# Edge attention, first groups: group 1 prepared in front of group 0's units, with group 0's linear term in other banks

**Profile.** One profiled execution on the slowest core, in us unless ns is written; L12 is line 12 of the kernel. 1 busy time (PEld: TensorE's weight loads), 2 busy tenths in 40 slices (PEclk: granted clock), 3 DMA queues, 4 the chain that ended last, 5 costly groups with the idle time before them and its releaser, 6 DMA issues. The chain is left out here.

```text
span 2075.4 us, 33849 instructions
## 1 busy us (share of the span) xinstructions
PE 1971.8 (95%) x12438; PEld 1633.7 (79%) x12438; DVE 1251.7 (60%) x2629; ACT 1000.3 (48%) x1675; POOL 223.8 (11%) x202
## 2 busy tenths in 40 slices
PE   6998999999999999999999789999999899898998
PEld 6997888888899999888888445757566588686898
DVE  7453665544455545655653656575665488887786
ACT  2553654333334434322332455462745246575996
POOL 1000000001111011011011161010100011100110
PEclk9999999999999999999999899999999999998999
DMA  3101001000100000101002321421414031001232
GB/s 117 52 30 41 0 0 41 0 0 0 40 1 0 0 0 0 31 1 41 41 0 81 112 82 62 134 92 60 136 32 154 6 117 63 31 0 51 77 107 92
DMA packets 81486, 99.92 MB, mean 48 GB/s; under 512 B 7408, under 2 KB 73584, under 8 KB 79088
## 3 DMA queue, kind: packets, MB, share of 16 engines
q1 hardware_dynamic: 81392, 98.65, 14.5%
HBM read 61.78 MB, written 33.55 MB: 46 GB/s over the span
## 5 line engine op out<-in xcount | busy, mean ns | idle before, releaser
L683 ACT ACTIVATE b_gate<-b_pG,b_bias 128x512 f32<-128x512 f32 (+1 forms) x504 | 304.2, 633 | 357.4 <-PE b_pG L55 356.7
L53 PE MATMUL b_pG<-b_xshi,b_whi 128*128 128x512 f32 (+1 forms) x1008 | 367.7, 365 | 6.7 <-DVE b_xslo L740 5.8
L54 PE MATMUL b_pG<-b_xslo,b_whi 128*128 128x512 f32 (+1 forms) x1008 | 366.9, 364 | 0.0
L55 PE MATMUL b_pG<-b_xshi,b_wlo 128*128 128x512 f32 (+1 forms) x1008 | 366.8, 364 | 0.0
L736 DVE CAST b_xshi<-HT 128x512 fp32r<-128x512 f32 (+3 forms) x144 | 59.6, 455 | 268.0 <-PE b_pG L55 267.9
L53 PEld LDWEIGHTS b_pG<-b_xshi,b_whi 128*128 128x128 f32 x1008 | 189.7, 188 | 34.0 <-DVE b_xslo L740 6.0
L54 PEld LDWEIGHTS b_pG<-b_xslo,b_whi 128*128 128x128 f32 x1008 | 189.8, 188 | 25.7
L55 PEld LDWEIGHTS b_pG<-b_xshi,b_wlo 128*128 128x128 f32 x1008 | 189.7, 188 | 25.6
L54 PE MATMUL b_pG<-b_hslo,b_whi 128*128 128x512 f32 (+1 forms) x576 | 205.1, 356 | 0.0
L55 PE MATMUL b_pG<-b_hshi,b_wlo 128*128 128x512 f32 (+1 forms) x576 | 205.1, 356 | 0.0
L53 PE MATMUL b_pG<-b_hshi,b_whi 128*128 128x512 f32 (+1 forms) x576 | 205.1, 356 | 0.0
(11 more groups left out here) (356 smaller groups left out, 3969.6 us busy)
## 6 DMA issues: line engine op xcount, KB each, us to landing
a_xt<-in_x SPq DMA_DIRECT2D x16, 512.0 KB, 5.5
h_scratch<-HT SPq DMA_DIRECT2D x4, 2048.0 KB, 7.6
l_x<-in_x SPq DMA_DIRECT2D x16, 512.0 KB, 3.9
l_w<-h_scratch SPq DMA_DIRECT2D x16, 512.0 KB, 5.0
x_scratch<-l_x SPq DMA_DIRECT2D x16, 512.0 KB, 3.1
c_x<-x_scratch SPq DMA_DIRECT2D x32, 256.0 KB, 3.7
x_scratch<-c_x SPq DMA_DIRECT2D x32, 256.0 KB, 2.9
l_x<-x_scratch SPq DMA_DIRECT2D x16, 512.0 KB, 3.8
```

The costliest lines, as they stand in the source:

```text
L53: nc.tensor.matmul(out, w_hi, x_hi, start=first, stop=False)
L54: nc.tensor.matmul(out, w_hi, x_lo, start=False, stop=False)
L55: return nc.tensor.matmul(out, w_lo, x_hi, start=False, stop=last)
L683: nc.scalar.activation(gate[s][:, g, 0:plan.n], pG[s][:, g, 0:plan.n], SIG[g], bias=bias[:, plan.p - 1, 2 * g + s:2 * g + s + 1])\
```

**Timings so far.**

| quantity | value |
|---|---|
| median of 3 runs | 2077.61 us (2077.38 to 2078.06) |
| the profiled execution's own time | 2076.97 us |
| its span | 2075.4 us |
| TensorE busy | 1971.8 us (95%) |
| VectorE busy | 1251.7 us (60%) |
| ScalarE busy | 1000.3 us (48%) |
| GpSimd busy | 223.8 us (11%) |
| mean granted clock of TensorE | 0.982 |

**Reference program.**

```python
h = jnp.maximum(_layernorm(x, axis=-1), 0.0)
Xq = (H @ W_lin.T).reshape(bt, n, h, dh)
Xv = (H @ W_val.T).reshape(bt, n, h, dh)
Qs, Kt = Xq[:, src], Xq[:, dst]
e = jnp.einsum('behd,hd->beh', jax.nn.leaky_relu(Qs + Kt, LRELU_SLOPE), a)
e = e + jnp.log(A0[src, dst] + EPS)[None, :, None]
# softmax of e over the edges of each source node, then
Y = jax.ops.segment_sum(attn[..., None] * Vt, src, num_segments=n)
return Y @ W_out.T
```

**Modification.** Group 0's linear term is held in `pZ[1]` in place of `pT`. `turn_back` of group 1 waits for the first sum with x and not for a linear term, and is placed before group 0 is turned; group 1's `turn`, `linear` and `turn_linear` are placed between group 0's projections. Group 0's units then follow the order of the later groups (group 2 turned back at unit 0, turned at unit 5, its linear term at units 6 and 7). On VectorE the one-hot columns and the edge cuts move into group 0's units 2 and 6. In the diff `@@` lines are cut to the engine.

```diff
+        def lin_bank(m, part):
+
+            return (pT if m else pZ[1])[:, part, :]
...
@@ tensor @@
                 def turn_back(q, m):
 
                     pe.wait_ge(landed[m % 2], 32 * (NJ // 2 * q + m // 2 + 1))
-                    wait(pe, sem["lin_done"], NJ * q + m)
+                    if m == 1:
+                        pe.wait_ge(sem["x1_done"], 1)
+                    else:
+                        wait(pe, sem["lin_done"], NJ * q + m)
...
                     for i in range(GG):
                         gather(q, m, i)
-                        if m == 0:
-                            if i == 0:
-                                turn(q, 1)
-                            if i == 1:
-                                linear(q, 1)
-                        elif n < end:
+                        if n < end:
                             if i == 5:
                                 turn(q, n)
...
-                        if m == 0:
-                            if i == 2:
-                                turn_linear(q, 1)
-                            if i == 3:
-                                turn_back(q, 2)
-                            if i == GG - 1:
-                                turn(q, 2)
-                        elif n < end:
+                        if n < end:
                             if i == 0:
                                 turn_back(q, n)
...
                 turn_back(0, 0)
                 sort_rows()
                 scale_row()
+                turn_back(0, 1)
                 turn_rows()
                 choose()
+                pe.wait_ge(sem["x1_done"], 2)
                 turn(0, 0)
                 weigh()
+                pe.wait_ge(tables.rows, COLS_KEPT)
                 linear(0, 0)
                 project(0, 0, 0)
+                turn(0, 1)
                 turn_linear(0, 0)
                 pe.wait_ge(tables.made, HAT)
                 project(0, 0, 1)
-                turn_back(0, 1)
+                linear(0, 1)
                 project(0, 0, 2)
                 project(0, 0, 3)
+                turn_linear(0, 1)
                 pe.wait_ge(tables.made, WEIGHT)
-                pe.wait_ge(tables.rows, COLS_KEPT)
                 group(0, 0)
-                linear(0, 2)
                 score(0, 0, GG // 2 - 1)
-                turn_linear(0, 2)
@@ scalar: order ahead of group 0's units @@
                 hi_halves(0, 0)
+                copy_linear(0, 0)
+                split_hi(0, 0, 0)
+                hi_halves(0, 1)
+                split_hi(0, 0, 1)
                 act.wait_ge(tables.made, WEIGHT)
                 nc.scalar.activation(tab["log_w"][:, :], weight, ACT.Ln)
-                copy_linear(0, 0)
-                for t in range(GT):
-                    split_hi(0, 0, t)
+                copy_linear(0, 1)
+                split_hi(0, 0, 2)
+                split_hi(0, 0, 3)
                 group(0, 0)
@@ vector: group 0's units @@
-                        if m and n < end and i == 3:
+                        if n < end and i == 3:
                             normalise(q, n)
                         if m + 1 < end and i % 2:
                             split_lo(q, m + 1, i // 2)
-                        if m == 0:
-                            for at, part in ((3, add_x), (4, measure), (4, moments), (6, normalise), (7, lo_halves), (7, split_lin)):
-                                if i == at:
-                                    part(q, 2)
-                        elif n < end:
+                        if m == 0 and i == 2:
+                            one_hot_columns()
+                        if m == 0 and i == 6:
+                            edge_cuts()
+                        if n < end:
                             for at, part in ((0, add_x), (0, measure), (1, moments)):
...
@@ vector: order ahead of group 0's units; edge_cuts is the last four lines of edge_rows, now on their own @@
                 moments(0, 0)
+                add_x(0, 1)
                 one_hot_rows()
                 normalise(0, 0)
+                measure(0, 1)
+                moments(0, 1)
                 edge_rows()
                 lo_halves(0, 0)
+                normalise(0, 1)
                 edge_weight()
                 split_lo(0, 0, 0)
                 split_lin(0, 0)
+                lo_halves(0, 1)
                 split_lo(0, 0, 1)
-                add_x(0, 1)
                 split_lo(0, 0, 2)
-                measure(0, 1)
-                moments(0, 1)
                 split_lo(0, 0, 3)
-                normalise(0, 1)
-                one_hot_columns()
+                split_lin(0, 1)
                 group(0, 0)
```

More of the change, by code:

```diff
@@ L1137, in linear @@
                     pe.wait_ge(sem["h_lo"], G + 1)
-                    strips = [pT[s * SLOTS:(s + 1) * SLOTS, 0, :] for s in range(2 * KD)]
+                    strips = [lin_bank(m, 0)[s * SLOTS:(s + 1) * SLOTS, :] for s in range(2 * KD)]
                     for i, rows in enumerate((hT_hi[m % 2], hT_lo[m % 2])):
@@ L1146, in turn_linear @@
                     for t in range(GT):
-                        last = nc.tensor.matmul(pT[:, 1, HEADS * t:HEADS * (t + 1)], lin_row[:, t * P:(t + 1) * P], tab["strip"][:, :],
+                        last = nc.tensor.matmul(lin_bank(m, 1)[:, HEADS * t:HEADS * (t + 1)], lin_row[:, t * P:(t + 1) * P], tab["strip"][:, :],
                                                 start=True, stop=True)
@@ L1372, in copy_linear @@
                     act.wait_ge(sem["lin_mm"], NJ * q + m + 1)
-                    nc.scalar.activation(lin_row, pT[:, 0, :], ACT.Copy).then_inc(sem["lin_row"], 1)
+                    nc.scalar.activation(lin_row, lin_bank(m, 0), ACT.Copy).then_inc(sem["lin_row"], 1)
                 def split_hi(q, m, t):
@@ L1415, in group @@
                             split_hi(q, m + 1, i // 2)
-                        if m == 0 and i == GG - 1:
-                            hi_halves(q, 2)
-                            copy_linear(q, 2)
                 def body(q, last=False):
@@ L1507, in split_lin @@
                         wait(dve, sem["moved"], 32 * q)
-                    part = pT[:, 1, 0:GT * HEADS].rearrange("p (t k h) -> p k t h", t=GT, k=KD)
+                    part = lin_bank(m, 1)[:, 0:GT * HEADS].rearrange("p (t k h) -> p k t h", t=GT, k=KD)
                     rows = lin_cols(lin, m // NJ)
@@ L1698, in edge_rows, with edge_cuts @@
                                            in1=pE[:, 0:NODES], op0=ALU.mult, op1=ALU.mult).then_inc(tables.made, 1)
+                def edge_cuts():
                     V.memset(tab["cut"][:, 0:1], 0.0)
```

**Estimate beforehand.** It took the kernel around the change to be bound by neither engine alone but by a chain not yet filled. Minus 10.5 plus 3 gave about 7.5 to 8 us saved: 2069.8 us, range 2065.8 to 2074.0.

**Effect.** Change in run time: -0.38%.

The changed kernel takes 2069.29 us in the median of seven runs (2067.88 to 2070.56); the kernel before took 2077.38 in the seven runs beside them (2075.08 to 2078.06). The ratio is 0.9962, 95% interval 0.9953 to 0.9971: 8 us, between 6.0 and 9.8. The profiled execution took 2067.97 us, its span 2066.4.

The account below looks back on a forecast made before the run.

Parts of the forecast that it names:

- The two waits of TensorE for group 1 behind the first unit: Between group 0's first unit and group 1's units: waits of 5.92 and 1.61 us would go, 7.5 us saved.
- about 1 us of slow matmuls: After each gap in group 0's units: removing the waits would also save about 1 us on slow matmuls.
- The wait for group 2 at the end of group 0's units: Most of the 2.46 us for group 2's low halves would go, perhaps 2 us, its preparation beginning at unit 0.
- The front, 1 to 2 us of new delay and about 1 of waits: Before the first unit: group 1's sum and statistics delay TensorE 1 to 2 us; moved work waits about 1 us.
- the moved work: Group 1's turn, linear term and turned rows, about 1 us each, go to the front, counted as moved, not added.
- Nothing later can absorb it: From group 1 on: TensorE's order is unchanged, so the 7.5 to 8 us saved would stay saved.
- the cuts and the one-hot columns together at 1 us: In group 0, where VectorE also prepares group 2: they can delay group 2's turn by 1 us.
- The strongest way to the other side: At unit 5 TensorE waits 5.9 us for group 2, the front grows 5 us, clock lower: about 2079 us.

**Why the prediction was right, and the step that missed.**

The forecast was 2069.8 us (2065.8 to 2074.0); the kernel took 2069.29, a ratio of 0.9962 (0.9953 to 0.9971) to the kernel before.

**The main cause** is that group 1's preparation no longer stands between group 0's units. In the kernel before TensorE stood still for 5.92 and 1.61 us there, and its granted clock was 0.85 over the 34.8 us from group 0's first unit to group 1's. With group 1 alone in front, group 2 at its old place and the edge cuts out of the way in group 3's, that stretch is 22.37 us at a clock of 1.00; the front (from the first transposes to group 0's first unit) is 5.5 us longer; the net is 6.95 us in the trace, and the kernel takes 2069.3 us where the kernel before took 2075.8 on the same chip. That run keeps group 0's linear term in its new banks and the one-hot columns in group 0's units; the old order with only these or the cuts moved was not run.

**The two waits of TensorE for group 1 behind the first unit, 7.5 us forecast, and about 1 us of slow matmuls:** right in the waits, low in the clock. With group 1 in front the stretch lost 12.4 us (34.80 to 22.37). Of these, 7.1 are idle time of TensorE (10.8 to 3.7), 2.7 are matrix work that only moved, and 2.7 are the work that stayed and ran faster (busy 24.01 to 18.64 us, less the moved 2.7).

**The wait for group 2 at the end of group 0's units, 2 us more:** right. Group 2's earlier start takes 22.37 us to 20.31, 2.06 us.

**The front, 1 to 2 us of new delay and about 1 of waits, beside the moved work:** right in size (2.6 us), half right in cause. The front grew by 5.3 us, of which 2.7 are the moved work (turn 0.88, linear term 1.00, turned rows 0.80). The forecast had it from group 1's sum on VectorE delaying group 0's own chain. That gave 1.1 us: TensorE's idle time in front rose from 3.8 to 4.9 us, and its longest wait there is 1.98 us for a VectorE instruction that now stands behind group 1's statistics. The other 1.5 us are the clock, which the forecast did not have; that the size came out is luck. Behind that idle time the granted clock was 0.58 for 4.1 us in the changed kernel, where the kernel before showed 1.00 at the same work (group 0's linear term and first projection, 4.1 us there and 2.5 before). Busy time by stretch, with the granted clock third from the end; first the changed kernel, then the kernel before:

```profile
1153.10:1157.60 4.50, 2.19 (x10) 1.17 (x11) 4.42 (x15) 1.02 (x1) 2.43 (x2) 1.00 0.40 121
1157.60:1161.70 4.10, 4.09 (x15) 1.96 (x16) 1.83 (x3) 0.60 (x1) 1.07 (x1) 0.58 0.79 251
```
```profile
1153.20:1157.50 4.30, 2.30 (x11) 1.15 (x10) 4.23 (x9) 2.08 (x2) 0.86 (x1) 1.00 0.17 26
1157.50:1160.50 3.00, 2.42 (x14) 1.39 (x15) 1.04 (x2) 1.45 (x3) 0.00 (x0) 1.00 0.85 312
```

These are the two levels of TensorE's clock, 2.4 GHz at 1.00 and, at 0.58, mostly 1.2 GHz.

**"Nothing later can absorb it", since TensorE's order from group 1 on is unchanged:** wrong, and this is the step that missed. The stretch from group 1's first unit to the next turn grew from 9.88 us to 12.00 and handed back 2.1 us. TensorE's order from group 1 on was indeed the same, but a copy by VectorE on which it waits was not at the same time. The change moved the edge cuts from a quiet place into group 0's unit 6, where GpSimd makes pairs in instructions of 3.6 us. There the two cuts took 6.12 us in place of 1.11, the copy of the linear term queued behind them, and TensorE waited 2.05 us for it. With the cuts moved to group 3 that stretch fell from 12.00 us to 9.74 and the kernel took 2065.9 us; with GpSimd's pairs moved instead and the cuts left, 9.82 us and 2066.4. The forecast had priced the cuts and the one-hot columns together at 1 us, about their length in a quiet place, and on group 2's turn, which stands ahead of the cuts and waited 0.33 us.

This is one lock, and the Trainium skill states it: by the page "SBUF — State Buffer", section "Who interferes with whom", a VectorE instruction with two SBUF inputs, or one in a 2-port mode, and a GpSimd instruction that reads SBUF exclude each other; of the 2-port modes it says "Whoever issues first gets the shared pair for the whole instruction". The trace agrees: the cuts end 0.6 and 0.3 us behind the ends of the pair instructions that ran when they started, and the pair instruction that starts while the first cut still runs takes 4.07 us in place of 3.6.

**The strongest way to the other side** was that VectorE's extra work in group 0 would make TensorE wait for group 2's normalising as long as it had for group 1's, for about 2079 us. The change did not do this; its wait there is 0.33 us. One order away it does: with group 2's preparation put back and the cuts ahead of its normalising, the normalising falls behind GpSimd's first pair instruction, takes 7.21 us in place of 2.24, TensorE waits 8.32 us, and the kernel takes 2079.8 us, slower than before (ratio 1.0014, 1.0005 to 1.0023). With the cuts elsewhere the same order takes 2069.3.

**In the sum** the misses cancelled: without the moved work the stretch of group 0 gave 11.8 us where 10.5 were forecast, 1.3 more, by its clock; the front cost 2.6 and the collision 2.1, together 4.7 where 3 were forecast. The forecast's own costs (1 to 2, about 1 and 1) add up to 3 to 4 us, so its terms give 6.5 to 7.5 us saved and not the 7.5 to 8 that it states. That 2069.8 us lies 0.5 us from the median is therefore in part luck. And 1.9 of the 9.0 us between the two profiled spans lie ahead of the changed code, so the forecast's 7.8 us stand beside 7.05 of the trace and 8.1 of the medians (6.0 to 9.8).

Left open is the second bank of group 0's linear term. With that term put back into the transposes' banks the kernel took 2073.0 us, 3.7 us more than the changed kernel, at ratios whose intervals do not overlap (0.9974 to 0.9993 against 0.9953 to 0.9971). With the cuts in group 3 as well it took 2069.3 us, 3.4 more than with the bank, but on another chip and with intervals that overlap. The stretches that the bank touches show about 1 us in both.

**What to carry to other kernels.**

A pipeline's first round deserves the order of its steady state: look for the first unit, and count what TensorE waits for between it and the second group; here TensorE was idle for 10.8 us of a stretch of 34.8. When a small VectorE instruction is moved, price it by what GpSimd runs at its new place and not by its length at the old one, and look what stands behind it in VectorE's queue. A VectorE instruction that is several times longer than its twin elsewhere in the trace, with no idle time before it, is waiting.

**What the runs showed of the hardware that was not expected.**

- One VectorE instruction can wait for nearly a whole GpSimd instruction, and two in a row may wait for one each: 0.43 us became 3.73 (cut), and two normalising instructions of 2.24 us together became 7.21. Where GpSimd stands still the two take 0.73 us, so even the usual 2.24 is mostly such waiting, for GpSimd's half of the same normalising.
- The same collision stands in a later group of both kernels. There the five pair instructions run until 1220.52 us in the changed kernel; a VectorE sum of 128x4 elements, 0.16 us elsewhere, takes 2.58 us and ends with them, and GpSimd's next instruction, on which the normalising waits, can start only then:

```profile
1217.96 2.58 DVE L1478 TENSOR_TENSOR c_ve<-c_ve,c_mv 128x4 f32<-128x4 f32 x1
```
```profile
1220.62 1.01 POOL L1074 TENSOR_TENSOR c_rstd<-c_ve,c_mhalf 128x4 f32<-128x4 f32 x1
```

TensorE then waits 2.73 us for that normalising. What moving these five would give was not run.
- The clock behind equal waits was not equal. In front of the turn in group 2's units TensorE waits 2.7 to 2.8 us in every trace, for the reason just told. In the kernel before the granted clock was 0.68 behind it, in the changed one 0.69, and in the run with group 2 late and the cuts elsewhere 1.00, all in the same code; the stretch to the next turn took 20.4, 20.4 and 18.9 us. With group 0's linear term in the transposes' banks the clock there was 0.50 and the stretch 21.1 us. One such stretch moves the time by 1.5 us or more, of the size of the effects argued over here. The three windows of 4.9 us behind that wait, one fence for each kernel, in that order:

```profile
1233.06:1238.00 4.94, 4.71 (x20) 3.25 (x24) 2.65 (x5) 1.97 (x4) 0.00 (x0) 0.68 0.52 151
```
```profile
1224.07:1229.00 4.93, 4.69 (x20) 3.21 (x24) 2.70 (x5) 2.02 (x4) 0.00 (x0) 0.69 0.46 144
```
```profile
1226.11:1231.00 4.89, 4.65 (x32) 2.70 (x32) 3.50 (x7) 2.85 (x5) 0.00 (x0) 1.00 0.47 149
```
